# The last two chunks' gated experts added on TensorE by the identity, and new orders of the last operations

### Which function is being tuned?

```python
def step(W, inp):                      # memory
    xt, vt = inp
    y = xt @ W.T
    err = y - vt
    gW = scale * (err.T @ xt)
    return (W - eta * gW, y)
...
for e in range(E):                     # experts, E = 16
    out = out + x @ expert_w[e] * gate[:, e:e + 1]
out = (out / acc[:, None]).reshape(B, S, H)
out = out + EPS * jnp.sum(top_p, axis=-1, keepdims=True)
...
xn = _layernorm(x, axis=-1)
s = _L0_attn_ref(xn, L0_attn_W0, L0_attn_Wkv, L0_attn_bkv, L0_attn_eta)
g = _silu(_L0_ffn_ref(xn, L0_ffn_router_w, L0_ffn_router_b, L0_ffn_expert_w))
x = x + s * g
```

### Which lines change?

- ScalarE gates chunks 58 and 60 and experts 0 to 7 of chunk 63 (before: chunks 58, 60 and 61). VectorE gates chunk 61 and experts 8 to 15 of chunk 63.
- Chunks 62 and 63 aren't folded by GpSimd (62) or reduced from all 8 products of a half by VectorE (63). TensorE multiplies their gated products by the identity, four experts (128 columns, float32) at a time, and accumulates in PSUM: four matmuls for chunk 62, four for chunk 63. VectorE then reduces 4 experts by 32 columns from PSUM.
- The last silu and the last result are one operation for a group of two chunks, not one for each chunk.
- On VectorE the residual of chunk 63 comes ahead of the selection of G60, the gating of chunk 59 ahead of that of G62, and other operations after the loop change places. On GpSimd the readouts of G56, G60 and G62 come earlier, and `pairs(59)` ahead of `quarters(58)`.

```diff
-SCALAR_GATED = (CHUNKS - 6, CHUNKS - 4, CHUNKS - 3)
+SCALAR_GATED = (CHUNKS - 6, CHUNKS - 4)
+
+ADDED_BY_PE = CHUNKS - 2
...
+        fours_ps = [e_bank[n][:].rearrange("p e c -> p (e c)")[:, 0:4 * COLS] for n in range(CHUNKS - ADDED_BY_PE)]
...  (GpSimd)
             readout(G52)
+            readout(G56)
             before_silu(G52)
             pairs(CHUNKS - 7)
-            readout(G56)
             shift_logits(G62)
             quarters(CHUNKS - 7)
             product(G52)
+            readout(G60)
             output(G52)
-            readout(G60)
+            readout(G62)
             pairs(CHUNKS - 6)
+            pairs(CHUNKS - 5)
             quarters(CHUNKS - 6)
-            pairs(CHUNKS - 5)
             quarters(CHUNKS - 5)
             pairs(CHUNKS - 4)
-            readout(G62)
             before_silu(G56)
             pairs(CHUNKS - 3)
-            pairs(CHUNKS - 2)
...  (ScalarE)
+            def first_half_gate(e):
+
+                if e == 0:
+                    act.wait_ge(half_done, 1)
+                    act.wait_ge(last_gates, CHUNKS - PAIRS)
+                ins = nc.scalar.activation(half_prod[:, 0, e], half_bank[0][:, e], ACT.Identity,
+                                           scale=gate[:, CHUNKS - 1, e:e + 1])
+                if e == EXPERTS // 2 - 1:
+                    ins.then_inc(first_half_gated, 1)
...
-            for e in range(EXPERTS):
-                scalar_gate(CHUNKS - 3, e)
+            for e in range(EXPERTS // 2):
+                first_half_gate(e)
...  (VectorE, sum_experts)
+                elif j >= ADDED_BY_PE:
+                    dve.wait_ge(fours_added, j - ADDED_BY_PE + 1)
+                    terms = fours_ps[j - ADDED_BY_PE].rearrange("p (e c) -> p e c", c=COLS)
...  (VectorE, order after the loop)
+            sum_experts(CHUNKS - 8)
+            gate_experts(CHUNKS - 7)
             fourth_factor(CHUNKS - 1)
-            gate_experts(CHUNKS - 7)
+            residual(CHUNKS - 1)
             choose(G60)
-            sum_experts(CHUNKS - 8)
+            top_logits(CHUNKS - 1)
             both_sums(G60)
-            residual(CHUNKS - 1)
-            top_logits(CHUNKS - 1)
...
+            gate_experts(CHUNKS - 3)
             final_gates(CHUNKS - 2)
             final_gates(CHUNKS - 1)
-            weights_total(G60)
+            gate_experts(CHUNKS - 2)
+            sum_experts(CHUNKS - 6)
             weights_total(G62)
-            gate_experts(CHUNKS - 2)
             sum_experts(CHUNKS - 5)
+            gate_second_half()
             sum_experts(CHUNKS - 4)
-            gate_half(0)
-            gate_half(1)
-            sum_half(0)
-            sum_half(1)
             last_readout(CHUNKS - 4)
             silu(G56)
-            last_silu(CHUNKS - 4)
             sum_experts(CHUNKS - 3)
-            last_result(CHUNKS - 4)
             sum_experts(CHUNKS - 2)
-            sum_halves()
+            sum_experts(CHUNKS - 1)
             last_readout(CHUNKS - 3)
             last_readout(CHUNKS - 2)
             last_readout(CHUNKS - 1)
-            last_silu(CHUNKS - 3)
...
+            last_silu(G60)
+            last_silu(G62)
+            last_result(G60)
+            last_result(G62)
...  (TensorE, after its last expert matmul)
+            def add_fours(j):
+
+                pe.wait_ge(gated, gated_count(j))
+                pe.wait_ge(scalar_gated, 1)
+                for n in range(4):
+                    last = nc.tensor.matmul(fours_ps[j - ADDED_BY_PE], ident[:],
+                                            prod[:, j % 3, 4 * n:4 * n + 4].rearrange("p e c -> p (e c)"),
+                                            start=(n == 0), stop=(n == 3))
+                last.then_inc(fours_added, 1)
...
+            add_fours(CHUNKS - 2)
+            add_half(0)
+            add_half(1)
```

More of the change, by code:

```diff
@@ L161, in program @@
         half_prod = sb("half_prod", [P, 2, EXPERTS // 2, COLS])
-        half_sum = sb("half_sum", [P, 2, COLS])
         zy = sb("zy", [P, CHUNKS - PAIRS, COLS])
@@ L277, in program @@
         half_done = sem("half_done")
-        half_gated = sem("half_gated")
-        half_summed = sem("half_summed")
+        first_half_gated = sem("first_half_gated")
+        second_half_gated = sem("second_half_gated")
+        fours_added = sem("fours_added")
         scalar_gated = sem("scalar_gated")
@@ L335, in _ @@
                 else:
-                    sp.wait_ge(last_out, end(g) - PAIRS)
+                    sp.wait_ge(last_out, g - G60 + 1)
                 sp.dma_start(out[:, of(g), :], result[:, of(g), :]).then_inc(stored, 16)
@@ L1012, in final_gates, with gate_second_half @@
                                                in1=unscale[:], op0=ALU.mult, op1=ALU.mult).then_inc(last_gates, 1)
-            def gate_half(side):
-                dve.wait_ge(half_done, side + 1)
+            def gate_second_half():
+                dve.wait_ge(half_done, 2)
                 dve.wait_ge(last_gates, CHUNKS - PAIRS)
[L1017 to L1029, removed]
+                nc.vector.tensor_tensor(half_prod[:, 1], half_bank[1],
+                                        gate[:, CHUNKS - 1, EXPERTS // 2:].unsqueeze(2).broadcast_to([P, EXPERTS // 2, COLS]),
+                                        ALU.mult).then_inc(second_half_gated, 1)
             def last_readout(j):
@@ L1039, in last_readout, with last_silu, last_result @@
                                                in1=y[:, r, i], op0=ALU.add, op1=ALU.mult).then_inc(last_zy, 1)
[L1041 to L1045, removed]
+            def last_silu(g):
+                r = g % G_RING
+                dve.wait_ge(last_th, end(g) - PAIRS)
+                dve.wait_ge(last_zy, end(g) - PAIRS)
                 dve.wait_ge(out_ready, g - G_RING + 1)
-                nc.vector.scalar_tensor_tensor(out=sg[:, r, i], in0=th[:, r, i], scalar=1.0, in1=zy[:, j - PAIRS],
+                nc.vector.scalar_tensor_tensor(out=sg[:, r, 0:size(g)], in0=th[:, r, 0:size(g)], scalar=1.0,
+                                               in1=zy[:, end(g) - size(g) - PAIRS:end(g) - PAIRS],
                                                op0=ALU.add, op1=ALU.mult).then_inc(last_sg, 1)
[L1050 to L1053, removed]
+            def last_result(g):
+                dve.wait_ge(last_sg, g - G60 + 1)
+                nc.vector.tensor_tensor(result[:, of(g), :], sg[:, g % G_RING, 0:size(g)], x_all[:, of(g), 0:COLS],
                                         ALU.add).then_inc(last_out, 1)
@@ L1226, in _ @@
             replace(CHUNKS - 1)
+            silu(G52)
             denominator(G60)
[L1228 to L1233, removed]
             sum_experts(CHUNKS - 7)
             gate_experts(CHUNKS - 5)
+            choose(G62)
+            guarded_divisor(G60)
+            both_sums(G62)
+            gate_factor(G60)
+            one_over_denominator(G60)
             denominator(G62)
@@ L1239, in _ @@
             final_gates(CHUNKS - 3)
+            weights_total(G60)
             gate_factor(G62)
             one_over_denominator(G62)
-            sum_experts(CHUNKS - 6)
+            gate_experts(CHUNKS - 3)
             final_gates(CHUNKS - 2)
             final_gates(CHUNKS - 1)
-            weights_total(G60)
+            gate_experts(CHUNKS - 2)
+            sum_experts(CHUNKS - 6)
             weights_total(G62)
-            gate_experts(CHUNKS - 2)
             sum_experts(CHUNKS - 5)
+            gate_second_half()
             sum_experts(CHUNKS - 4)
-            gate_half(0)
-            gate_half(1)
-            sum_half(0)
-            sum_half(1)
             last_readout(CHUNKS - 4)
             silu(G56)
-            last_silu(CHUNKS - 4)
             sum_experts(CHUNKS - 3)
-            last_result(CHUNKS - 4)
             sum_experts(CHUNKS - 2)
-            sum_halves()
+            sum_experts(CHUNKS - 1)
             last_readout(CHUNKS - 3)
@@ L1416, in last_experts, with add_half @@
                     ins.then_inc(half_done, 1)
+            def add_fours(j):
[6 more added lines that the diff above has]
+                last.then_inc(fours_added, 1)
+            def add_half(side):
+                if side == 0:
+                    pe.wait_ge(first_half_gated, 1)
+                else:
+                    pe.wait_ge(second_half_gated, 1)
+                for n in range(2):
+                    last = nc.tensor.matmul(fours_ps[1], ident[:],
+                                            half_prod[:, side, 4 * n:4 * n + 4].rearrange("p e c -> p (e c)"),
+                                            start=(side == 0 and n == 0), stop=(side == 1 and n == 1))
+                if side == 1:
+                    last.then_inc(fours_added, 1)
             pe.wait_ge(ident_ready, 1)
```

### Where does the old version spend its time?

How to read it: one execution, slowest core, us unless ns; L and a number is a source line. 1 busy time by engine, 2 the same in 40 slices (tenths; PEclk the granted TensorE clock), 3 DMA queues, 4 the chain that set the end, 5 groups by cost and what they waited for, 6 DMA issues and landing times.

```text
span 271.1 us, 9482 instructions; the slowest of 8 cores (270.1 to 271.1 us)
## 1 busy us (share of the span) xinstructions
PE 258.1 (95%) x2813; PEld 251.4 (93%) x2813; DVE 226.5 (84%) x1099; ACT 161.7 (60%) x663; POOL 191.7 (71%) x482
## 2 busy tenths in 40 slices
PE   7799999999999999999999999999999999999870
PEld 7689889999999999999999999999999999999760
DVE  2999489888899888998999898998987787968876
ACT  1468466656566556666566656566565765554492
POOL 4137857597768877797779876796779876774853
PEclk9999999999999999999999999999999999999996
DMA  6999500000000000000000000000000000000000
GB/s 157 301 342 335 204 1 2 2 1 4 12 1 15 2 0 13 2 12 4 12 0 13 5 1 12 2 12 2 15 1 12 0 13 4 1 12 4 10 11 19
DMA packets 4225, 10.66 MB, mean 39 GB/s; under 512 B 720, under 2 KB 2768, under 8 KB 3280
## 3 DMA queue, kind: packets, MB, share of 16 engines
q1 hardware_dynamic: 4176, 10.07, 11.9%
HBM read 9.02 MB, written 1.05 MB: 37 GB/s over the span
## 4 chain that ended last, share of the span: by engine, by line
PE 85%; issue 4%; DVE 4%; POOL 3%; DMA 2%; ACT 1%; SPq 0%; POOLq 0%; DVEq 0%; ACTq 0%
PE e_bank L1400 27%; PE chain_bank L1365 9%; PE chain_bank L1379 7%; PE t_bank L1278 5%; PE power_bank L1328 5%; PE power_bank L1317 5%; PE factor_bank L1336 5%; PE factor_bank L1342 4%; PE chain_bank L1373 4%; PE eighth_bank L1350 3%; PE gram_bank L1305 3%; PE gram_bank L1306 3%; PE gram_bank L1308 3%; PE power_bank L1322 2%; PE eighth_bank L1356 2%
## 5 line engine op out<-in xcount | busy, mean ns | idle before, releaser
L427 POOL TENSOR_TENSOR pair<-prod 128x256 f32<-128x256 f32 x63 | 45.7, 727 | 31.0 <-DVE prod L918 27.6
L1400 PE MATMUL e_bank<-w_hi,xt_hi 128*128 128x256 f16 x240 | 64.1, 273 | 0.0
L1400 PE MATMUL e_bank<-w_hi,xt_lo 128*128 128x256 f16 x240 | 62.5, 273 | 0.0
L1400 PE MATMUL e_bank<-w_lo,xt_hi 128*128 128x256 f16 x240 | 61.4, 273 | 0.0
L406 POOL TENSOR_TENSOR xt_lo<-xt,xt_hi 128x256 f16<-128x256 f32 x63 | 42.3, 671 | 14.8 <-ACT xt L584 12.8
L578 ACT ACTIVATE xt_hi<-t_bank 128x256 f16<-128x256 f32 x63 | 24.3, 385 | 42.4 <-PE t_bank L1278 42.1
L571 ACT ACTIVATE xs<-x_all,shift,root 128x256 f32<-128x256 f32 x64 | 38.0, 598 | 8.9 <-DVE shift L807 8.2
L1365 PE MATMUL chain_bank<-state_vr,xt 128*128 128x80 f32 x256 | 41.7, 261 | 0.0
L918 DVE TENSOR_TENSOR prod<-e_bank,gate 128x512 f32<-128x512 f32 x59 | 40.2, 682 | 0.2 <-PE e_bank L1400 0.2
L1365 PEld LDWEIGHTS chain_bank<-state_vr,xt 128*128 128x128 f32 x256 | 37.7, 191 | 0.3
L1379 PE MATMUL chain_bank<-err,xs 128*128 128x32 f32 x252 | 35.5, 239 | 0.0
(11 more groups left out here) (168 smaller groups left out, 805.1 us busy)
## 6 DMA issues: line engine op xcount, KB each, us to landing
x_all<-x_rows SPq DMA_DIRECT2D x7, 1024.0 KB, 17.6
out_rows<-z_sum SPq DMA_DIRECT2D x15, 64.0 KB, 1.6
x_all<-x_rows SPq DMA_DIRECT2D x2, 256.0 KB, 4.1
x_all<-x_rows SPq DMA_DIRECT2D x1, 512.0 KB, 6.9
w_raw<-experts SPq DMA_DIRECT2D x1, 512.0 KB, 7.7
bias_state<-small SPq DMA_DIRECT2D x1, 104.5 KB, 4.7
out_rows<-z_sum SPq DMA_DIRECT2D x2, 32.0 KB, 1.6
```

The source lines that it names most:

```text
L427: nc.gpsimd.tensor_tensor(pair[:, j % 3].rearrange("p e c -> p (e c)"), prod[:, j % 3, 0:half].rearrange("p e c -> p (e c)"), prod[:, j % ...
L1400: ins = nc.tensor.matmul(bank[:, own, :], x, w[:, own, :], start=(piece == 0), stop=(piece == PIECES - 1), skip_group_check=True)
```

### What were the times without the change?

| | us |
|---|---|
| median of 3 runs | 273.61 (273.35 to 274.33) |
| the profiled execution | 273.47 |
| its span, first to last instruction | 271.1 |
| busy: TensorE matmul | 258.1 (95%) |
| busy: VectorE | 226.5 (84%) |
| busy: GpSimd | 191.7 (71%) |
| busy: ScalarE | 161.7 (60%) |

### Faster or slower?

Run time went down by 0.8%.

The kernel became faster: 270.95 us (270.69 to 272.65) against 273.54 us for the kernel before, each the median of eight runs, a ratio of 0.992 with a 95% interval of 0.9897 to 0.9943. On the 273.6 us of the time before that ratio is 2.2 us (1.6 to 2.8); the medians themselves differ by 2.6. 1.4 had been forecast.

The account below looks back on a forecast made before the run. Took the wait for ScalarE's third chunk, then GpSimd's second fold, to set the end; with it gone, VectorE's queue would end near 267.5, about 1.4 us earlier: 273.6 - 1.4 gives 272.2 us, range 271.3 to 273.2.

Parts of the forecast that it names:

- ScalarE's third chunk and the folds behind it: After the last expert product (262.77): ScalarE gates chunk 61 until 264.95, GpSimd folds chunks 61 and 62 until 266.42, then sums.
- A rival: Follow-up's theory: VectorE's queue after the last expert product set the end; without adds 1.4 to 1.9 us later; no chance given.
- GpSimd's second fold: Fold of chunk 62, until 266.42 before the change: claimed as the end of the wait that ends last, before VectorE's sums.
- the engines' own steps: After the change: ScalarE done near 263.7, chunk 61's fold near 264.2, VectorE's gating until about 263.5, TensorE's adds near 264.9.
- The feared stall: VectorE's fixed order stalls on late or slower-clocked identity matmuls and a later tanh: two stalls of 1 us each, 274.2 us.
- VectorE's queue from 263.5 to the end: Claimed to set the end after the change: sums until 266.4, then readouts, silus and results until near 267.5.
- The silu's wait for the tanh: In VectorE's queue after chunk 60: wait for ScalarE's tanh plus the silu of the group before, together 0.8 us.
- the sum of chunk 61: In VectorE's queue, after the tanh wait and silu: claimed to add 0.57 us.
- The two sums over 128 columns: In VectorE's queue after the sum of chunk 61: 0.36 us each, ending at 266.4.
- the sum and readout of chunk 60: First in VectorE's queue from 263.5: claimed to take 0.8 us.
- the last seven operations: End of VectorE's queue: readouts, silus and results, seven where nine took 1.2 us, ending near 267.5.
- the earlier residual: Upstream, residual ahead of a selection and a sum: TensorE may get 0.2 of 0.72 us back, much hidden behind VectorE's queue.

### Why was the prediction right, and where it was too small?

**The main cause.** The change takes ScalarE's third chunk of gating off the path that leads to the end, and with it relieves VectorE and GpSimd of the last sums, which stood close behind. With that chunk alone put back into the changed kernel, VectorE's last operation came 0.95 us later, counted from its last state update; with the adds on TensorE alone taken out, 0.58 us; with both, 1.78 of the 2.04 us by which the change had shortened that stretch. Counted from the kernel with both put back, ScalarE's relief alone saves 1.20 us and the adds alone 0.83. That kernel took 273.32 us, a ratio to the kernel before of 0.9982 (0.9959 to 1.0005).

**Right: the limit is not TensorE but ScalarE's third chunk and the folds behind it.** A rival, that VectorE's own load after the last expert product set the end, would have had the kernel lose 1.4 to 1.9 us without the adds; it lost 0.58. Two half sums of 1.08 us moved the silu by 0.42 only, since part of them fell into time in which VectorE otherwise waited for the tanh. That the two removals together cost 0.25 more than one by one fits VectorE's load as a second limit close beside the first. And ScalarE's late chunk reached the end by a second way beside the folds: with it alone put back, the tanh that stands behind the gating in ScalarE's order came late, VectorE waited 0.73 us for it, and the silu started 0.72 us later; the late fold made it 0.22 longer.

**Partly wrong: how the folds reached VectorE.** The prediction let the last sum wait for GpSimd's second fold. In the kernel before that fold ended at 266.42, and the sum of chunk 62 started at 267.19; it was not waiting. VectorE had been stopped earlier. Its readout and its silu, both with two inputs in SBUF, ran beside the two folds and took 0.71 and 0.86 us, where after the change they took 0.34 (beside the end of a fold; 0.25 beside none, with ScalarE's third chunk back) and 0.29, and the sums stood in the queue behind them. A fold added to the changed kernel whose result nobody reads lengthened the silu from 0.29 to 0.52 us and brought VectorE's end 0.24 later: that is the hold without any data behind it. The wait that the prediction named stood right behind: with both parts put back, the silu went ahead of the second fold on two of the eight cores and ended 0.6 us earlier than on the others; the sum then did wait for the fold, and the end came only about 0.1 us earlier.

The Trainium skill, page "SBUF — State Buffer", section "Who interferes with whom", says that a VectorE instruction with two SBUF inputs contends with a GpSimd instruction that reads SBUF, and that the later one is blocked until the first is over. With that rule the traces agree, both ways round: in each profile in which the silu came up during a fold, it ended 0.14 to 0.16 us after that fold's end; on the two cores on which it went first, the fold took 0.78 and 0.88 us in place of 0.72; and a `tensor_reduce` of one input took 0.58 us beside a fold (chunk 60, after the change) and 0.57 while GpSimd stood idle (chunk 60, with both parts put back).

The hold is still there after the change: a VectorE operation on 2 columns (`eps_term`) took 0.53 us in place of 0.15 beside a fold and ended 0.02 us after it, in the stretch of VectorE's queue that leads to the end. What its removal would give was not run.

**Right: the engines' own steps.** ScalarE done near 263.7 (measured 263.50), the fold of chunk 61 near 264.2 (264.32), VectorE's second half gated near 263.5 (263.50), the adds near 264.9 (264.71), about 0.27 us a matmul (1.06 for four). The last agreement is luck: 0.27 was the length of one record of a transpose, which has one record each, while each add has two of 275 ns, started 0.11 us apart. The feared stall on these matmuls did not come: the granted clock was 1.00 from 262 to 266 us, and they were over 0.64 us ahead of the sum of chunk 62.

**The mis-sized term: VectorE's queue from 263.5 to the end.** The prediction added up durations to 266.4 for the last sum and 267.5 for the end; these came at 265.83 and 266.97. The silu's wait for the tanh and the silu itself were put at 0.8 and took 0.55 (264.38 to 264.93). A VectorE operation starts up to 0.1 us before the one ahead of it has ended, so the sum of chunk 61 lasted 0.58 us but moved the end of the queue by 0.42 (264.93 to 265.35), where 0.57 was said. The two sums over 128 columns, put at 0.36 each, took 0.48 together. That is 0.25, 0.15 and 0.24 us too much. Against it, the sum and readout of chunk 60 took 0.95 for 0.8, beginning 0.07 earlier, and the last seven operations 1.14 for 1.1. Together that is, to 0.01, the 0.53 us by which the end came before 267.5.

**What the earlier residual gave is not shown.** The prediction gave TensorE 0.2 us for it and counted nothing, as much of it would be hidden behind VectorE's queue. TensorE's wait did fall from 0.72 to 0.50 us, and its last expert product ended 0.22 us earlier, counted from the last state update. But that product had been over for 0.52 us when VectorE came to gate it (262.58 and 263.10), and VectorE's queue had started at 260.14, when a GpSimd fold released it, and shows no wait for TensorE from there on. In the kernel with both parts put back the product came as early, and ScalarE's gating ended only 0.05 us earlier than before the change. No run moved the residual alone.

So 1.46 us had been forecast on the way from the old end to the new one, and 0.53 more came: 2.0 of a stretch, from the last state update to VectorE's last operation, that is 2.04 us shorter, inside the 2.2 us (1.6 to 2.8) that the ratio gives. The forecast of 1.4 named the right change with two thirds of its size.

### What carries over to other kernels?

An operation whose duration doubles where another engine works beside it is a wait that no semaphore shows: compare its duration with that of the same form elsewhere before naming what the queue behind it waits for. Add up a queue by the spacing of starts, not by durations. Where two limits stand close beside one another, expect two removals to cost more together (1.78) than one by one (0.95 + 0.58), and do not read what a part is worth from one side alone: ScalarE's relief was worth 0.95 where the adds stood beside it, and 1.20 without them.

### What did the runs show of the hardware?

- VectorE's operations with two SBUF inputs and a GpSimd fold exclude one another, but a held operation does not need its whole time afterwards: the silu of 0.29 us ended 0.15 us after the fold (266.57 and 266.42 before; 264.63 and 264.48 with the fold of chunk 62 back). It goes both ways: a fold that came up behind the silu took 0.78 or 0.88 us in place of 0.72.
- A sum over 128 columns to 32 took 0.28 us with its input in PSUM (with that fold put back) and 0.36 us from SBUF (in the kernel before). The Trainium skill, page "VectorE: DVE Perf Modes", section "The TRN2 errata — SBUF-src ops pay a fixed extra latency per instruction", gives VectorE a larger fixed part for a source in PSUM (120 cycles) than in SBUF (58). For this reduce the measurement says the opposite, by 0.08 us.
- A tanh of 32 columns took 0.32 us after a pause of ScalarE and 0.70 us close behind its gating (with the third chunk back), which suggests that the duration of a queued activation holds time spent behind the others.
